# Four attention layers on one core: split queries and keys copied from SBUF straight into the operand stacks

**Profile.** The page is one execution under the profiler, slowest core; times in us unless marked ns, Lnnn a source line. Parts: engine busy times, 40 slices in busy tenths (PEclk is TensorE's granted clock), DMA queues, the critical chain, the costliest instruction groups (busy, mean ns, idle before and its releaser), DMA issues. The chain is left out here.

```text
span 1548.5 us, 28963 instructions
## 1 busy us (share of the span) xinstructions
PE 1172.5 (76%) x9520; PEld 882.0 (57%) x9520; DVE 907.9 (59%) x2609; ACT 555.2 (36%) x1090; POOL 446.7 (29%) x443
## 2 busy tenths in 40 slices
PE   1466666666669988988898889988888868887775
PEld 1344343444436666766676676666666656666665
DVE  1477777785566645655565656554574666666432
ACT  5122111222135434543455344543455323333321
POOL 2011110121115232324232442323242453333332
PEclk8566666676588889888988889888988878888887
DMA  3343333323443344134423543134421342222100
GB/s 60 54 72 61 61 61 60 61 64 57 91 77 99 77 87 93 31 68 105 93 49 62 138 98 71 47 72 88 81 64 43 70 111 62 64 63 64 43 15 21
DMA packets 101333, 106.72 MB, mean 69 GB/s; under 512 B 22104, under 2 KB 90856, under 8 KB 97000
## 3 DMA queue, kind: packets, MB, share of 16 engines
q1 hardware_dynamic: 101224, 105.35, 33.0%
HBM read 74.82 MB, written 29.83 MB: 68 GB/s over the span
## 5 line engine op out<-in xcount | busy, mean ns | idle before, releaser
L1111 DVE TENSOR_REDUCE peak<-bank 128x1 f32<-128x320 f32 (+1 forms) x544 | 266.0, 499 | 192.5 <-PE bank L695 185.9
L695 PE MATMUL bank<-stacks 97*128 97x64 bf16 (+1 forms) x1280 | 217.9, 273 | 183.0 <-DMA stacks<-k_terms 149.4
L695 PEld LDWEIGHTS bank<-stacks 97*128 97x128 bf16 x1280 | 90.3, 113 | 257.6 <-DMA stacks<-k_terms 127.7
L961 ACT ACTIVATE p_lat<-bank 128x512 f32<-128x512 f32 x256 | 147.8, 599 | 75.1 <-PE bank L728 71.9
L1332 POOL TENSOR_TENSOR h_t_lo<-h_full,h_t_hi 128x512 fp32r<-128x512 f32 x96 | 123.3, 1284 | 119.9 <-DVE h_t_hi L1210 119.9
L917 ACT ACTIVATE o_full<-bank,col 128x256 f32<-128x256 f32 x64 | 26.8, 470 | 358.5 <-PE bank L622 358.5
L752 PE MATMUL bank<-p_ctx,va_ctx 128*32 128x256 f32 x1280 | 119.8, 451 | 41.4 <-DVE o_t L1148 36.1
L591 PE MATMUL bank<-y_t_hi,w_hi 128*128 128x256 f32 x384 | 118.9, 310 | 7.4 <-POOL y_t_lo L1326 5.6
L728 PE MATMUL bank<-stacks 99*128 99x256 bf16 x512 | 109.5, 307 | 14.0 <-ACT p_lat L961 8.1
L591 PE MATMUL bank<-w_hi,h_t_hi 128*128 128x256 f32 x384 | 113.0, 294 | 2.3 <-POOL h_t_lo L1332 2.2
L592 PE MATMUL bank<-y_t_lo,w_hi 128*128 128x256 f32 x384 | 110.2, 287 | 0.0
(11 more groups left out here) (132 smaller groups left out, 3014.8 us busy)
## 6 DMA issues: line engine op xcount, KB each, us to landing
stacks<-k_terms SPq DMA_DIRECT2D x96, 160.0 KB
q_terms<-q_term SPq DMA_DIRECT2D x192, 64.0 KB
stacks<-q_terms SPq DMA_DIRECT2D x32, 384.0 KB
w_raw<-in_w SPq DMA_DIRECT2D x38, 256.0 KB, 5.6
stacks<-q_terms SPq DMA_DIRECT2D x32, 256.0 KB
k_terms<-k_term SPq DMA_DIRECT2D x96, 80.0 KB
x_in<-y_out SPq DMA_DIRECT2D x24, 256.0 KB, 3.8
xc<-x_in SPq DMA_DIRECT2D x24, 256.0 KB, 5.4
```

The lines of the kernel that those rows point to most:

```text
L695: last = pe.matmul(tile(S0, n)[:, i * cfg.keys:(i + 1) * cfg.keys], stack_q(s)[0:KS, h0 + i, t * P:(t + 1) * P], stack_k(s)[0:KS, (h0 + i) ...
L961: act.activation(dst.rearrange("p a s -> p (a s)"), src, ACT.Exp).then_inc(exp_done, 1)
L1111: dve.tensor_reduce(peak[:, t, h0:h0 + cfg.spu], src, AX.X, ALU.max).then_inc(peak_done, 1)
```

**Old kernel.**

| stretch, us | layer | PE busy | DVE busy | ACT busy | POOL busy | granted clock | DMA share |
|---|---|---|---|---|---|---|---|
| 160 to 260 | 0 | 61.34 | 75.66 | 19.97 | 10.49 | 0.63 | 0.34 |
| 660 to 760 | 1 | 86.72 | 58.84 | 46.11 | 33.95 | 0.86 | 0.36 |
| 1360 to 1460 | 3 | 77.47 | 57.00 | 32.10 | 32.83 | 0.84 | 0.28 |
| whole span | | 1172.5 (76%) | 907.9 (59%) | 555.2 (36%) | 446.7 (29%) | 0.795 | 0.33 |

**Task.**

```python
# layers 1 and 2: x is the context, latents the tokens
h = jnp.concatenate([x, latents], axis=1)
q = (latents @ q_w + q_b).reshape(b, k_len, NH, DH)
kv = (h @ kv_w + kv_b).reshape(b, p + k_len, NH, DH, 2)
kmat, v = (kv[..., 0], kv[..., 1])
attn = jnp.einsum('bkhd,bnhd->bhkn', q, kmat) / DH
attn = softmax(jnp.where(full_mask, attn, -jnp.inf))
attn_out = jnp.einsum('bhkn,bnhd->bkhd', attn, v).reshape(b, k_len, H)
attn_out = attn_out @ out_w + out_b + residual
out = rmsnorm(attn_out, postnorm_w)
out = gelu(out @ mlp_w1 + mlp_b1) @ mlp_w2 + mlp_b2
return out + residual
```

**Patch.** The two DRAM buffers of terms, their stores and the loads from them are gone. Each term is copied from the tile in SBUF where it was made to its rows in the stack. SP issues the six copies of the queries, ScalarE the six of the keys, each at the place "A load" in its own order. To make that copy possible, the columns of the query and key weights are put into another order when the weights are split (feature of the head first, then head), and the two biases are loaded in that order; the order of the heads in the stacks changes with it. A term's tile is written again only when the copies of the element before it have landed. The loops are written out, so all turns stand in the program. The table of times is unchanged but for the rows of the stores.

```diff
-            turn(0, 0, -2)
-            turn(0, 0, -1)
-            for layer in range(NL):
-                turn(layer, 0, 0)
-                turn(layer, 0, 1)
-                with eng.Fori(0, 2) as j:
-                    turn(layer, j, 2)
-                    turn(layer, j, 3)
-                turn(layer, 0, 6)
-                turn(layer, 0, 7)
-            turn(NL, 0, 0)
+            for k in range(-2, NL * B + 1):
+                turn(0, 0, k)
...
                 if n == 0:
-                    pe.wait_ge(stack_loaded[s.par], after(stack_loaded[s.par], s, ALL))
+                    pe.wait_ge(mask_row_loaded[s.par], after(mask_row_loaded[s.par], s, ALL))
+                    pe.wait_ge(q_loaded[s.par], after(q_loaded[s.par], s, ALL))
+                    pe.wait_ge(k_loaded[s.par], after(k_loaded[s.par], s, ALL))
...
             def keys_h(s, _):
-                act.wait_ge(k_written, after(k_written, s))
+                b = s.before(1)
+                if b.cfg:
+                    act.wait_ge(k_loaded[b.par], after(k_loaded[b.par], b, ALL))
                 act.activation(key_part(cfg, k_term[:, 0, :, :]), key_part(cfg, k_full), ACT.Copy).then_inc(k_h, 1)
...
+            def load_keys(s, _):
+
+                cfg, dh = s.cfg, s.cfg.dh
+                wait_full(act, s.before(2), O0, -1)
+                if cfg.n == 0 and s.k < 2:
+                    act.wait_ge(filled, 2 * s.k + 2)
+                if cfg.n == 1 and s.k < 2:
+                    act.wait_ge(old_max_gone, s.k + 1)
+                act.wait_ge(k_l, after(k_l, s, ALL))
+                for i, term in enumerate(K_TERMS):
+                    act.dma_start(stack_k(s)[dh * i:dh * (i + 1), :, :].rearrange("d (g c) k -> d g c k", c=cfg.kc),
+                                  k_term[0:cfg.kp, term, 0:cfg.kc, 0:cfg.keys]).then_inc(k_loaded[s.par], 16)
...
-            def queries_store(s, t):
-
-                cfg = s.cfg
-                dst = of(q_dram[cfg.n], s)[t].rearrange("d h s -> h d s")
-                which = (q_h, q_m, q_l)[t]
-                sp.wait_ge(which, after(which, s, ALL))
-                per = P // cfg.dh
-                for c in range(DC):
-                    sp.dma_start(dst[c * per:(c + 1) * per], q_term[:, t, c, :]).then_inc(q_written, 16)
...
-                sp.wait_ge(q_written, after(q_written, s, ALL))
                 dh = cfg.dh
-                terms = of(q_dram[cfg.n], s).rearrange("t d h s -> (t d) (h s)")
-                for first, n in Q_RUNS:
-                    sp.dma_start(stack_q(s)[dh * first:dh * (first + n), :, :].rearrange("p h s -> p (h s)"),
-                                 terms[0:n * dh, :]).then_inc(loaded, 16)
-                sp.wait_ge(k_written, after(k_written, s, ALL))
-                terms = of(k_dram[cfg.n], s).rearrange("t d h s -> (t d) (h s)")
-                for i, term in enumerate(K_TERMS):
-                    sp.dma_start(stack_k(s)[dh * i:dh * (i + 1), :, :].rearrange("p h s -> p (h s)"),
-                                 terms[dh * term:dh * (term + 1), :]).then_inc(loaded, 16)
-
+                sp.wait_ge(q_l, after(q_l, s, ALL))
+                for i, term in enumerate(Q_TERMS):
+                    sp.dma_start(stack_q(s)[dh * i:dh * (i + 1), :, :].rearrange("d (g c) q -> d g c q", c=DC),
+                                 q_term[:, term, :, :]).then_inc(q_loaded[s.par], 16)
```

More of the change, by code:

```diff
@@ L49 @@
 K_TERMS = (0, 0, 0, 1, 1, 2)
-Q_RUNS = ((0, 3), (3, 2), (5, 1))
 MASK_ROW = 96
@@ L83, in __init__ @@
         self.norm_steps = 15 if norm == "ln" else 16
-        self.stack_dmas = len(Q_RUNS) + len(K_TERMS) + 1
         self.a_use = {name: i for i, name in enumerate(
@@ L91, in __init__ @@
                      M0: self.ot_uses + 2 + (6 if mlp else 0)}
+        self.q_per, self.k_per = P // self.dh, self.kp // self.dh
         self.width = {"q": D, "k": self.kvw, "v": self.kvw, "o": D}
@@ L95, in __init__, with head_at, place_of, kv_place_of @@
             self.width.update(w1=FF, w2=D)
+    def head_at(self, j):
+        return j % DC * self.q_per + j // DC
+    def place_of(self, h):
+        return h % self.q_per * DC + h // self.q_per
+    def kv_place_of(self, h):
+        kv = h * self.kvheads // self.heads
+        return kv % self.k_per * self.kc + kv // self.k_per
 S0, T0, O0, A0, M0 = 0, 2, 4, 5, 6
@@ L139 @@
     "A q.term":       ( 14.95,  14.09,  20.65),
-    "A q.store":      ( 15.03,  16.26,  21.09),
-    "A q.store+":     (  1.32,   1.39,   0.55),
     "A q.term+":      (  0.65,   0.48,   0.60),
@@ L150 @@
     "A k.l":          ( 11.60,  19.50,  11.60),
-    "A k.store":      (  6.62,  16.74,  11.00),
-    "A k.store+":     (  4.08,   0.54,   1.13),
     "A load":         ( 28.95,  22.46,  29.68),
@@ L232, in timetable @@
     repeat("A", "q.term", 4)
-    repeat("A", "q.store", NTERM)
     if cfg.latent:
         chain("A", "k", "k.act", "v", "v.out")
-    repeat("A", "k.store", NTERM)
     chain("A", "k.h", "k.r", "k.m", "k.l", "load", "ctx v", "ctx v.act")
@@ L369, in program @@
         row = sb("row", [P, 3, D])
+        qk_bias = sb("qk_bias", [P, len(LAYERS), 2, DC])
         bq_scaled = sb("bq_scaled", [P, len(LAYERS), DC])
@@ L427, in program @@
         NL = len(LAYERS)
[L428 to L431, removed]
         x_dram = [x] + [nc.dram_tensor(f"x_in{n}", (B, S, D), F32, kind="Internal").ap()
@@ L447, in program @@
         va_ready, va_ctx_ready = counted("va_ready", lambda c: int(c.latent)), counted("va_ctx_ready", 2)
-        q_written, k_written = counted("q_written", 16 * NTERM * DC), counted(
-            "k_written", lambda c: 16 * NTERM * c.kc)
-        stack_loaded = paired("stack_loaded", lambda c: 16 * c.stack_dmas)
+        q_loaded, k_loaded, mask_row_loaded = (
+            paired("q_loaded", 16 * len(Q_TERMS)), paired("k_loaded", 16 * len(K_TERMS)), paired("mask_row_loaded", 16))
         masks_loaded = paired("masks_loaded", lambda c: 48 * (c.mask == "add"))
@@ L495, in piece, with by_head, by_dim @@
             return part[:, W_AT[name] + i * n:W_AT[name] + (i + 1) * n]
+        def by_head(cfg, name, part):
+            if name not in ("q", "k"):
+                return part
+            per = cfg.q_per if name == "q" else cfg.k_per
+            return part.rearrange("p (c h d) -> p c h d", h=per, d=cfg.dh)
+        def by_dim(cfg, name, part):
+            if name not in ("q", "k"):
+                return part
+            per = cfg.q_per if name == "q" else cfg.k_per
+            return part.rearrange("p (c d h) -> p c h d", h=per, d=cfg.dh)
         def key_part(cfg, buf):
@@ L694, in scores @@
                 for i in range(cfg.spu):
+                    kv = cfg.kv_place_of(cfg.head_at(h0 + i))
                     last = pe.matmul(tile(S0, n)[:, i * cfg.keys:(i + 1) * cfg.keys],
                                      stack_q(s)[0:KS, h0 + i, t * P:(t + 1) * P],
-                                     stack_k(s)[0:KS, (h0 + i) * cfg.kvheads // cfg.heads, :], start=True, stop=True)
+                                     stack_k(s)[0:KS, kv, :], start=True, stop=True)
                 last.then_inc(bank_full[slot(S0, n)], 1)
@@ L722, in scores_t @@
                         last = pe.matmul(tile(T0, n)[half:half + SC, i // 2 * S:(i // 2 + 1) * S],
-                                         stack_k(s)[0:KST, h * cfg.kvheads // cfg.heads, cfg.c0:cfg.c0 + SC],
-                                         stack_q(s)[0:KST, h, :], start=True, stop=True)
+                                         stack_k(s)[0:KST, cfg.kv_place_of(h), cfg.c0:cfg.c0 + SC],
+                                         stack_q(s)[0:KST, cfg.place_of(h), :], start=True, stop=True)
                 else:
@@ L728, in scores_t @@
                         last = pe.matmul(tile(T0, n)[:, t * S:(t + 1) * S],
-                                         stack_k(s)[0:KST, h, t * P:(t + 1) * P],
-                                         stack_q(s)[0:KST, h, :], start=True, stop=True)
+                                         stack_k(s)[0:KST, cfg.kv_place_of(h), t * P:(t + 1) * P],
+                                         stack_q(s)[0:KST, cfg.place_of(h), :], start=True, stop=True)
                 last.then_inc(bank_full[slot(T0, n)], 1)
@@ L853, in keys_full @@
                     act.activation(k_full[:, c, 0:S], tile(A0, 2)[:, c * S:(c + 1) * S], ACT.Identity,
-                                   bias=column(cfg, "bk", c)).then_inc(k_full_ready, 1)
+                                   bias=qk_bias[:, cfg.n, 1, c:c + 1]).then_inc(k_full_ready, 1)
             def fill(_, n):
@@ L876, in context_keys_full @@
                                    tile(A0, 0)[0:cfg.kp, c * SC:(c + 1) * SC], ACT.Identity,
-                                   bias=column(cfg, "bk", c, cfg.kp)).then_inc(ctx_k_ready, 1)
+                                   bias=qk_bias[0:cfg.kp, cfg.n, 1, c:c + 1]).then_inc(ctx_k_ready, 1)
             def keys_h(s, _):
@@ L967, in _ @@
```

(49 more changed lines are left out.)

**Forecast.** It took TensorE's waits for the stack before each element's scores, 149.4 us idle, as the bound. Sum: 1550 - 46 (layer 0 and start) - 32 (layers 1 and 2) - 8 (loops) + 4 (layer 3) = 1468 us; range 1425 to 1515.

**Effect.** The changed kernel takes 1573.52 us (median of 4 runs, 1568.79 to 1578.46) against 1550.03 us before. It is slower, by 23 us. The profiled execution took 1578.46 us, its span is 1576.7 us.

The account below looks back on a forecast made before the run.

Parts of the forecast that it names:

- Short pieces should spread better: Layer 0: copies in short pieces should beat 884 KB in 12.3 us; 5 us less in each of eight turns.
- The start (6 us of those 46): Start of the kernel: 6 us less, counted with the eight turns of layer 0 to make 46 us.
- a wait of 5 us that goes: Layers 1 and 2: keys can start some 4 us earlier, so TensorE's wait of 5 us for the stack goes.
- a stall of 3 us that comes: Layers 1 and 2: ScalarE frees MLP banks nearly 5 us later, TensorE stalls about 3; 2 us left in each of 16 turns.
- Layer 3 (4 us more): Layer 3: no wait for the stack to win; 128-byte pieces and ScalarE's issues may cost 4 us.
- The loops (8 us less, without a row): Whole kernel: loops written out give some 8 us, an estimate without a profile row.
- The other side that I named: Copies land 4 us later in each of 24 turns, plus ScalarE's 3 us in 16: about 1575 us; slower had chance 0.07.

**Why the prediction was wrong.**

The forecast was 1468 us, the measured time is 1573.5. The main cause of the outcome: copying the terms from SBUF to SBUF into a few neighbouring stack rows is slower than the loads from DRAM were (24.2 us lost up to the start of layer 1), and ScalarE, which issues half the copies, holds up the hidden layer of the MLP (21.0 us lost from layer 3 on, and the gain of layers 1 and 2 eaten up). With both undone (rows six apart, all copies issued by SP) the kernel takes 1432.2 us, 7.4% less than the kernel before (1549.35 us). The change also wrote out the loops, and that alone gives 18.7 us; beside the kernel before with its loops written out (1530.7 us) the copies cost 43 us, not 23. The new order of the weights' columns and the new waits were not tried alone; with them in place the kernel with both causes undone is faster than before, and TensorE's only wait for the split weights, at the start, grew from 10.2 to 14.4 us.

- **"Short pieces should spread better" (layer 0, 46 us less): wrong in sign.** This is the step of the forecast that failed by most: it took the loads from DRAM to be slow for their bytes (884 KB in 12.3 us) and gave the copies 5 us less a turn without a row for it. The page's sizes give 816 KB for these loads, and in that stretch other transfers ran too, 118 GB/s in all. The first part of the span, up to layer 1, grew by 24.2 us, and the scores came 15.56 us after the first copy of the queries was issued, not 12.34. With the destination rows six apart instead of side by side, and bytes, pieces and issue unchanged, it was 9.54 us, a turn fell from 44.3 to 37.4 us and the kernel took 1507.1 us. In layer 1 the copies of an element took some 8 us at 195 to 243 GB/s instead of some 15 us at about 111. So what slowed the copies is where the rows lie: each copy of layer 0 writes 8 neighbouring partitions, each of layer 1 writes 16. That a copy reads SBUF, or moves in pieces of 1 KB, did not make it slow by itself.
- The Trainium skill has a rule for this, on the page "SBUF — State Buffer", section "Door 1: The DMA port swizzle (why `[64,N]` ≈ `[32,N]`)": a transfer's bandwidth depends on how many of 16 ports its partitions reach, partitions 0 to 15 reach four of them, and their limit is about 109 GB/s. The trace agrees in layer 1, where a copy writes 16 rows: 111 GB/s. By the same rule 8 neighbouring partitions would reach two ports (an estimate from the page's figure: half of that, 54 GB/s). That the trace does not bear out: the six copies of 128 KB took 15.56 us in a turn of layer 0, which is 51 GB/s, but other transfers ran beside them, all together moved 88 GB/s, and from 272 to 274 us, with the queries' copies alone on the way, it was 85 GB/s. No run here counts the ports themselves; what is shown is that spreading the rows removes the limit.
- **The start (6 us of those 46): no gain.** The longest wait of TensorE for a stack was 18.1 us before and 17.9 us after.
- **Layers 1 and 2 (32 us less, from a wait of 5 us that goes and a stall of 3 us that comes): wrong in sign, and hidden by the loops.** This part fell by 17.0 us, but with the loops written out alone, the terms still going through DRAM, it fell by 24.2 us; the copies themselves cost 7.3 us there. The stall was sized rightly: the sum had 48 us for 16 turns, and TensorE waited 47.1 us for the hidden activations in 14 waits, 3.60 us in the turn looked at, although ScalarE's six issues took 4.4 us and not the 2.63 that SP had taken for the loads, so that the activations came 6.1 us later. What was mis-sized is the gain. The sum took off 16 times 5, which is 80 us; the waits for the stack were 70.7 us there (450 to 1150 us), of which the written-out loops alone take away 15.3 and the copies another 45.5, and a wait of 9.9 us at the entry of layer 1 stayed. That is no more than the stall. The next wait, for VectorE to read the maxima out of a bank, then grew from 9.1 us (loops written out alone) to 23.9 us (450 to 1150 us), and the sum had nothing for it.
- **Layer 3 (4 us more): the right mechanism, mis-sized five times.** It cost 21.0 us, 3.2 us a turn. With SP issuing the keys, and the 128-byte pieces kept, the turns went back from 41.0 to 37.9 us. So nearly all of it was that ScalarE issues the copies; its six issues (4.1 us) fall between the hidden activations, and the third key term is long done by then. More than half of the loss shows not as idle time but as slower matmuls: from layer 3 on, the same 2397 matmuls took 314.0 us at a granted clock of 0.80, and 302.8 us at 0.83 with SP issuing the keys. That layer 3 showed no wait for the stack meant it had nothing to win, not that it had nothing to lose.
- **The loops (8 us less, without a row): too small.** Alone they give 18.7 us (1530.7 us). I had looked at TensorE's turns in layer 0, which are 41 us in and out of the loop. In layers 1 and 2, SP takes 1.45 us for two stores in the loop and 1.17 us when all turns are written out, and its issues lead to the load that TensorE waits for: for the same element of layer 2 that wait was 6.04 us before and 3.49 us without the loops.
- The other side that I named (a chance of 0.07 for slower), copies landing later than the loads from DRAM together with ScalarE's stall, had both causes right. That its 1575 us lies so near to 1573.5 is luck: 4 us in 24 turns and 3 us in 16 are 144 us, and neither 1550 nor the forecast of 1468 us with that added gives 1575. It had the late copies in 24 turns; they bound in layer 0 and at the entry of layer 1 alone, and in the rest of layers 1 and 2 stood hidden behind ScalarE's stall; layer 3, where 21.0 us were lost, was not in it. With only the issue moved to SP the kernel took 1541.2 us and waited 34.0 us for the copies in layers 1 and 2.

**What to carry to other kernels.**

A copy between partitions of SBUF is not priced by its bytes: look at how many partitions, and how far apart, one transfer writes, and if the order of the rows is free (as in a contraction), spread them. Do not put transfers, nor a wait for their data, on an engine whose next instruction frees a bank that TensorE needs; price them by the issue time of that form of transfer. Where that engine has nothing urgent, a second issuing engine can pay: in layer 0, with the rows six apart, it was worth 18.8 us. Take a gain from the total of the waits in the profile, not from one turn, and no more than once when two parts of a change shorten the same wait. Two causes can hide each other (66 and 32 us alone, 141 us together here), so a wait that goes without a gain calls for the next one to be found, not for the change to be dropped.

**What the runs showed of the hardware that was not expected.**

- Rows side by side or six apart: 30336 packets of one queue took 10.4% of the DMA engines' span in the first case and 6.0% in the second, with the same 17.71 MB.
- Issuing a copy from SBUF to SBUF kept SP's sequencer for 0.61 us (queries, 128 pieces of 1 KB) and ScalarE's for 0.64 us (keys, pieces of 128 to 1280 bytes; medians of 192 each), where a load of keys from DRAM took 0.37 us on SP.
- In a loop SP issued more slowly: in layers 1 and 2 it took 1.45 us for two stores instead of 1.17. Since its issuing stood ahead of a wait, this cost time: with the loops written out alone the kernel took 1530.7 us against 1549.4. Turns of layer 0 stayed at 41 us.
- A short stall of TensorE costs more than its length. In the changed kernel it sat idle for 3.85 us until 721.20 us, waiting for the hidden activations; the windows around it (length, busy times, clock, DMA share, GB/s) are

```profile
716.00:718.00 2.00, 1.35 (x12) 1.09 (x10) 0.00 (x0) 0.00 (x0) 0.00 (x0) 1.00 1.16 154
718.00:720.00 2.00, 0.00 (x0) 0.00 (x0) 0.00 (x0) 0.99 (x1) 0.00 (x0) 0.80 1.12 116
720.00:722.00 2.00, 0.80 (x3) 0.81 (x4) 0.82 (x3) 1.86 (x5) 0.32 (x1) 0.50 1.10 120
722.00:724.00 2.00, 2.00 (x11) 1.91 (x11) 1.84 (x5) 0.00 (x0) 1.64 (x2) 0.50 1.13 115
724.00:726.00 2.00, 2.00 (x11) 1.89 (x11) 1.22 (x3) 0.84 (x2) 0.84 (x2) 0.50 1.12 106
726.00:728.00 2.00, 2.00 (x18) 1.88 (x18) 1.03 (x3) 0.98 (x3) 1.03 (x1) 0.99 1.17 116
```

The clock went from full speed (2.4 GHz) to half (1.2 GHz) for some 7 us, part of the idle time included, in which a full window held 11 matmuls instead of 18. The waits for the stack in the kernel before did the same and more: a turn of layer 1 had a granted clock of 0.86 there, against 0.93 in the changed kernel. With neither wait (rows six apart and all copies issued by SP) a whole turn of layer 1 had 1.00.
